# Joining the column halves of float32 matmuls and issuing them between the gate/up matmuls of another tile

### What is the reference?

```python
    # attention block: per head, over 1024 tokens
    D = jnp.exp(log_D - max_log_D)
    qk = jnp.einsum('bhsd,bhtd->bhst', qh, kh) / jnp.sqrt(jnp.float32(dh))
    C = qk * D
    normalizer = jnp.maximum(jnp.abs(jnp.sum(C, axis=-1, keepdims=True)), jnp.exp(-max_log_D))
    h = jnp.einsum('bhst,bhtd->bhsd', C / (normalizer + EPS_BACKEND), vh)
...
    # feed-forward block: H, I = 512, 1408; fp4_linear quantises both operands by blocks of 16
    gate = fp4_linear(x, w_gate)
    y = fp4_linear(x, w_up)
    h = jax.nn.silu(gate) * y
    return fp4_linear(h, w_down)
...
    x = x + _L0_xattn_ref(_layernorm(x, axis=-1), ctx_1024, ctx_1024, ...)
    x = x + _L0_ffn_ref(_layernorm(x, axis=-1), L0_ffn_w_gate, L0_ffn_w_up, L0_ffn_w_down)
```

### What was edited?

A u product no longer runs as two matmuls on the output rows 0 to 63 and 64 to 127; it is one matmul on 128 rows. The 4 Sbd products and 8 D products are so 12 matmuls where there were 24. In every turn they are issued one by one ahead of the last 12 of the 24 gate/up matmuls of the third piece, of the tile two before. The accumulation order changes from all Sbd products first to pair after pair. All semaphore waits stand ahead of the first of them. The st products, which stay in halves, move from ahead of the first down piece to behind it. The four tiles of the start-up code have the 12 products in a row, in the place where they were.

```diff
--- before.py
+++ after.py
@@ -244,7 +244,6 @@
         RT = R2[:, 3 * P:4 * P]
         WROW = bank[3][:, 0:P]
         U = [b[:, 0:HC * DA].rearrange("p (c r d) -> p c r d", r=2, d=DA) for b in (R2, R0)]
-        HALF = [slice(0, P // 2), slice(P // 2, P)]
         ST = R1[:, 0:HC * DA].rearrange("p (c d) -> p c d", d=DA)
 
         S_ = {n: sem("s_" + n) for n in (
@@ -474,12 +473,15 @@
             elif t.has(1):
                 e.wait_ge(s_h[n + 1], t.done(1))
 
+            rider = t.back(-2)
             for c in range(EC):
                 if n == 2 and c == 1 and t.has(2) and t.back(-7).live(NT):
                     pe_pick_mm(e, t.back(-7))
                 hi, lo = xqT[t.parity][:, c, :], xqT[t.parity][:, EC + c, :]
                 first, last = c == 0, c == EC - 1
                 for k, (o, x, w) in enumerate(((g, hi, wgT[0]), (y, hi, wuT[0]), (g, hi, wgT[1]), (y, hi, wuT[1]), (g, lo, wgT[0]), (y, lo, wuT[0]))):
+                    if n == 2 and c >= 2 and t.has(2) and rider.live(NT):
+                        pe_u_part(e, rider, 6 * (c - 2) + k)
                     i = e.matmul(o[:, 0:width], x, w[:, c, n0:n0 + width], start=first and k < 2, stop=last and k >= 4)
             i.then_inc(s_gu[n], 1)
 
@@ -554,30 +556,33 @@
                     i = e.matmul(gates(t)[1], pick[:, k, :], gpart[:, k, :], start=(k == 0), stop=(k == 1))
                 i.then_inc(S_["pick_mm"], 1)
 
+        def pe_u_part(e, t, k):
+
+            later = t.back(-5)
+            if k == 0:
+                if later.live(NT + 1) and later.slot % 4 == 0 and later.has(4):
+                    e.wait_ge(S_["cols"], later.quads(4))
+                if later.live(NT):
+                    e.wait_ge(S_["xT"], later.done())
+                    if later.at_start(7):
+                        e.wait_ge(S_["gr"], later.quads_of(4, 3))
+                e.wait_ge(s_Sbd[0], t.done())
+                e.wait_ge(s_Sbd[1], t.done())
+                e.wait_ge(S_["xw"], t.done())
+                e.wait_ge(S_["vc"], t.done())
+                e.wait_ge(s_C[0], t.done())
+                e.wait_ge(s_C[1], t.done())
+            c, j = divmod(k, 3)
+            o = U[c // 2][:, c % 2]
+            if j == 0:
+                return e.matmul(o.rearrange("p r d -> p (r d)"), xw[:, c, :], Sbd[:, c, :, :].rearrange("p r d -> p (r d)"),
+                                start=(c % 2 == 0), stop=False)
+            i = e.matmul(o[:, j - 1, :], D[:, j - 1, c, :], vc[t.parity][:, 2 * c + j - 1, :], start=False, stop=(c % 2 == 1 and j == 2))
+            return i.then_inc(S_["u"], 1) if k == 11 else i
+
         def pe_u(e, t):
-            later = t.back(-5)
-            if later.live(NT + 1) and later.slot % 4 == 0 and later.has(4):
-                e.wait_ge(S_["cols"], later.quads(4))
-            if later.live(NT):
-                e.wait_ge(S_["xT"], later.done())
-                if later.at_start(7):
-                    e.wait_ge(S_["gr"], later.quads_of(4, 3))
-            e.wait_ge(s_Sbd[0], t.done())
-            e.wait_ge(s_Sbd[1], t.done())
-            e.wait_ge(S_["xw"], t.done())
-            for c in range(HC):
-                o = U[c // 2][:, c % 2].rearrange("p r d -> p (r d)")
-                for half in HALF:
-                    e.matmul(o[half, :], xw[:, c, half], Sbd[:, c, :, :].rearrange("p r d -> p (r d)"), start=(c % 2 == 0), stop=False)
-            e.wait_ge(S_["vc"], t.done())
-            e.wait_ge(s_C[0], t.done())
-            e.wait_ge(s_C[1], t.done())
-            for c in range(HC):
-                for par in range(2):
-                    for half in HALF:
-                        i = e.matmul(U[c // 2][half, c % 2, par, :], D[:, par, c, half], vc[t.parity][:, 2 * c + par, :],
-                                     start=False, stop=(c % 2 == 1 and par == 1))
-            i.then_inc(S_["u"], 1)
+            for k in range(12):
+                pe_u_part(e, t, k)
 
         def pe_st_mm(e, t):
             later = t.back(-5)
@@ -654,11 +659,10 @@
                 pe_gate_mm(e, t1)
             if t8.live(NT):
                 pe_gu(e, t8, 2)
-            if t6.live(NT):
-                pe_u(e, t6)
+            if t9.live(NT):
+                pe_down(e, t9, 0)
+            if t6.live(NT):
                 pe_st_mm(e, t6)
-            if t9.live(NT):
-                pe_down(e, t9, 0)
             if t9.live(NT):
                 pe_down(e, t9, 1)
             if t1.live(NT):
```

More of the change, by code:

```diff
@@ L656, in pe_turn @@
                 pe_gu(e, t8, 2)
-            if t6.live(NT):
-                pe_u(e, t6)
-                pe_st_mm(e, t6)
             if t9.live(NT):
                 pe_down(e, t9, 0)
+            if t6.live(NT):
+                pe_st_mm(e, t6)
             if t9.live(NT):
```

### Where does the old version spend its time?

One profiled execution on the slowest core, in us unless ns is written; L12 is line 12 of the kernel. 1 busy time (PEld: TensorE's weight loads), 2 busy tenths in 40 slices (PEclk: granted clock), 3 DMA queues, 4 the chain that ended last, 5 costly groups with the idle time before them and its releaser, 6 DMA issues. The chain is left out here.

```text
span 1867.3 us, 40020 instructions
## 1 busy us (share of the span) xinstructions
PE 1752.4 (94%) x13049; PEld 970.8 (52%) x13049; DVE 1558.1 (83%) x3213; ACT 1413.9 (76%) x2943; POOL 1186.7 (64%) x1189
## 2 busy tenths in 40 slices
PE   4557999999999999999999999999999999999997
PEld 3434555555555555555555555555555555555543
DVE  8997878888887888879787888888888888889983
ACT  7766777877887787778777878787787878776653
POOL 7765666566665656666666666756665666656652
PEclk8668999999999999999999999999999999999998
DMA  6334455445444544444444444544444444444422
GB/s 216 102 86 90 118 118 130 99 122 118 115 119 106 129 103 118 122 126 105 109 126 108 122 117 118 118 114 120 117 117 105 122 125 111 118 95 112 94 65 60
DMA packets 342128, 211.66 MB, mean 113 GB/s; under 512 B 275200, under 2 KB 281856, under 8 KB 341920
## 3 DMA queue, kind: packets, MB, share of 16 engines
q1 hardware_dynamic: 341920, 209.10, 45.1%
HBM read 125.93 MB, written 17.30 MB: 77 GB/s over the span
## 5 line engine op out<-in xcount | busy, mean ns | idle before, releaser
L483 PE MATMUL bank<-wgTh,xqT 128*128 128x512 f16 (+1 forms) x1536 | 556.6, 363 | 11.3 <-DMA xqT<-xqs 11.2
L483 PE MATMUL bank<-wuTh,xqT 128*128 128x512 f16 (+1 forms) x1536 | 556.2, 362 | 0.0
L1073 POOL TENSOR_TENSOR stage<-stage,hs 128x512 f32<-128x512 f32 (+1 forms) x192 | 190.6, 993 | 415.7 <-DVE stage L1282 415.7
L608 PE MATMUL bank<-wdTh,work 128*128 128x512 f16 x704 | 268.9, 382 | 15.9 <-DMA work<-stage 15.9
L483 PE MATMUL bank<-wgTl,xqT 128*128 128x512 f16 (+1 forms) x768 | 278.0, 362 | 0.0
L483 PE MATMUL bank<-wuTl,xqT 128*128 128x512 f16 (+1 forms) x768 | 278.0, 362 | 0.0
L609 PE MATMUL bank<-wdTl,work 128*128 128x512 f16 x704 | 267.5, 380 | 0.0
L610 PE MATMUL bank<-wdTh,work 128*128 128x512 f16 x704 | 267.3, 380 | 0.0
L483 PEld LDWEIGHTS bank<-wgTh,xqT 128*128 128x128 f16 x1536 | 150.5, 98 | 170.9 <-DMA xqT<-xqs 18.0
L1126 POOL TENSOR_TENSOR stage<-stage,hinv 128x512 f32<-128x512 f32 (+1 forms) x192 | 231.4, 1207 | 8.2 <-DVE hinv L1367 8.1
L483 PEld LDWEIGHTS bank<-wuTh,xqT 128*128 128x128 f16 x1536 | 150.6, 98 | 147.6 <-issue 1.1
(11 more groups left out here) (209 smaller groups left out, 3868.2 us busy)
## 6 DMA issues: line engine op xcount, KB each, us to landing
mb<-max_dram SPq DMA_DIRECT2D x64, 512.0 KB, 4.3
x<-in_x_dram SPq DMA_DIRECT2D x64, 256.0 KB, 2.9
cf<-in_ctx_dram SPq DMA_DIRECT2D x64, 256.0 KB, 3.7
cn<-in_ctx_dram SPq DMA_DIRECT2D x64, 256.0 KB, 3.7
wb<-warp_dram SPq DMA_DIRECT2D x128, 128.0 KB, 3.2
out_dram<-ob SPq DMA_DIRECT2D x64, 256.0 KB, 3.7
xb<-in_x_dram SPq DMA_DIRECT2D x60, 256.0 KB, 2.7
work<-stage SPq DMA_TRANSPOSE x192, 3.1
```

Source lines behind the costliest of these rows:

```text
L483: i = e.matmul(o[:, 0:width], x, w[:, c, n0:n0 + width], start=first and k < 2, stop=last and k >= 4)
L608: e.matmul(DOWN[:, :], hi, wdT[0][:, c0 + c, :], start=(c0 + c == 0), stop=False)
L1073: e.tensor_tensor(blocks(hx[:, n0:n0 + w]), blocks(hx[:, n0:n0 + w]), per_block(hs2[:, n0 // BLOCK:(n0 + w) // BLOCK]), ALU.mult).then_inc ...
```

### What were the times without the change?

| what | value |
|---|---|
| time, median of 3 runs | 1869.51 us (1869.01 to 1869.76) |
| time of the profiled execution | 1869.01 us |
| span of the profiled execution | 1867.3 us |
| TensorE matmul (PE) busy | 1752.4 us, 94% |
| TensorE weight load (PEld) busy | 970.8 us, 52% |
| VectorE (DVE) busy | 1558.1 us, 83% |
| ScalarE (ACT) busy | 1413.9 us, 76% |
| GpSimd (POOL) busy | 1186.7 us, 64% |
| PE busy from 700 to 1000 us | 297.02 us at granted clock 1.00 |
| PE busy from 1000 to 1300 us | 298.46 us at granted clock 1.00 |
| PE idle from 400 to 1700 us, waiting for VectorE's state St | 5.1 us in 12 waits |
| the same, for the transposed input of gate/up by DMA | 4.5 us in 9 waits |
| the same, for the transposed input of down by DMA | 1.7 us in 2 waits |

### What was predicted before the run?

TensorE was taken to bound the steady part; Sbd 0.88, D 0.88 and exposed loads 0.4 less 1.87 us before give +0.29 us a tile, +17 us in 60 tiles, a little absorbed: 1885 us, range 1862 to 1893 us.

### What happened to the run time?

New time over old: 1.011, so slower.

The changed kernel takes 1887.66 us (median of 4 runs, 1887.36 to 1894.13) where the kernel before took 1869.32 us in the same session: 1.011 times the time before, 95% interval 1.0093 to 1.0129. It is slower by 18.3 us, 0.29 us for each of 64 tiles: a small loss, but clear of the noise. Three more runs of it are on record, at 1891.11, 1892.03 and 1892.68 us; with them the median of seven is 1891.11 us and the loss 21.8 us. The last of these is the profiled execution, with a span of 1891.0 us; it spends some 4 us more than the profile of before already ahead of the fourth tile, in start-up.

A forecast was written before the change was run, and what follows sets the result against it.

The forecast's parts named there:

- TensorE bounds the steady part: Steady part, 400 to 1600 us: TensorE busy over 297 us of every 300 us, inputs of u written several microseconds early.
- joining saves no streaming: u products on TensorE: full width streams in 0.88 us each for Sbd and D, against 0.94 and 0.93 us before.
- a 128-column load holds the load path about 105 ns: Weight loads of joined u products: 128 float32 columns, at 0.8 ns a column, estimated to occupy the load path 105 ns.
- one of two loads is exposed: D products: gate/up matmul ahead hides the first load, not the second; about 0.05 us exposed eight times, 0.4 us a tile.
- The order of the st products: Narrow st products moved behind the first down product: as many changes of width as before.
- The sum: TensorE per tile: 0.88 + 0.88 + 0.4 - 1.87 = +0.29 us; in 60 tiles +17 us, a little less as waits absorb it.
- The strongest rival: D products: second load hidden too, a full load in 58 ns; 0.1 us saved a tile, 1863 us; chance of faster 0.3.

### Why was the prediction right?

The forecast was 1885 us, slower, with 1862 to 1893 us as range; the changed kernel takes 1887.66 us as the median of four runs, 1891.11 us as that of all seven. Both lie in the range.

The main cause is the weight load of the joined D products. A D product streams 65 columns, which takes 54 ns a record at the granted clock of 1.00, but a record of 128 float32 weight columns holds the load path for about twice that (joined records in a row start 0.111 us apart), and only one load runs ahead: a record's load starts when the record before it starts. Joining the halves alone, with the products left in a row at their old place, took the D products from 0.93 to 1.83 us a tile and the kernel from 1870.3 to 1904.9 us. Issuing each product between two gate/up matmuls hides the first of its two loads and so gives about half of that back: 1.34 us a tile (8 x 0.168 us) and 1887.66 us.

Point by point:

- That TensorE bounds the steady part: nearly right. It was busy 1191 of 1200 us, but most of the 8.87 us of idle time stood in every fourth turn. The program goes in turns of one tile, and every fourth has more work for TensorE and waited for the state St and for DMA inputs. In it the change cost nothing (a mean of 29.38 us before, 29.19 us after); in the three turns between, most of them of 26.00 us before and 26.41 us after, TensorE alone sets the time. The twelve products, which now start about 2 us earlier (12 x 0.163 us), waited for nothing from 400 to 1600 us. With only the st products moved, TensorE had 0.24 us more to do in each tile, and the kernel took 2.2 us more (1872.47 against 1870.27 us), because waits for the state St (5.1 us down to 0.5 us) and for the transposed gate/up input (4.5 us to none) vanished.
- That joining saves no streaming: right. Two half-width records run side by side, so that four joined Sbd products take 0.89 us where eight halves took 0.94 us. Between float16 matmuls an Sbd product takes the same 0.22 us as in a row, so the alternation of precision costs nothing there.
- That a 128-column load holds the load path about 105 ns, read from the slope of load durations: right in size. Its own 0.8 ns a column would give 102 ns. Not every load lies on that slope: the 128-column float32 loads of the transposes by identity last 141 ns in the trace of before, and why stays open. In a row the joined D records take 0.114 us each, and the load group shows 190 ns a record after the change against 138 ns for 64 columns before, 0.81 ns a column. With 96 columns in place of 128 in six of eight D products, such a product took 0.14 us instead of 0.17 us and the kernel 1882.69 us, and three turns of four were 0.16 us shorter, which is 6 x 0.026 us. With 130 columns streamed instead of 65 a product took 0.22 us, 0.055 us more rather than the 0.108 us that the streaming adds, since the longer stream covers part of the load.
- That one of two loads is exposed, 0.05 us eight times a tile: right. Half of the D records take 276 ns and half 220 ns, 56 ns more in every product.
- The order of the st products, said to leave the number of changes of width as it was: the number is right, the cost is not zero. The gap ahead of u went, but the st products with their own gap take 0.71 us where they took 0.57 us, +0.04 us in all.
- The sum: two errors cancelled, and that is luck. +0.29 us a tile was forecast on TensorE and +0.40 us is there (2.54 us became 2.23 + 0.71 us): 0.07 us more for the twelve products, 0.04 us more for the st products. Only "a little" was taken as absorbed, and every fourth turn absorbed all of it, so that the mean period rose by 0.32 us. Times 60 tiles that is 19 us, and 18.3 us were measured over four runs, 21.8 us over seven.
- The strongest rival, a full-width load in 58 ns with nothing exposed and 1863 us, is refuted by the joined products in a row: 0.114 us a record. The reading behind it was that 32 half loads in 0.93 us mean 58 ns for a full one. In the trace of before the loads of the two halves start in pairs, 6 to 7 ns apart, and last 134 to 139 ns each: they run side by side, so a pair costs the time of one half load.

The Trainium skill, page "TensorE: Matmul & The Clock Gate", section "LDWEIGHTS (loading the stationary operand)", gives the load time as the number of weight columns over 1.2 in ns, and so 107 ns for 128 columns as an estimate. For float32 the trace agrees: joined D records in a row start 0.111 us apart. A float16 load of 128 columns lasts 98 ns in all in the trace, less than that estimate, and here the measurement decides. The Trainium skill's page "TensorEngine Tiling (Array Packing)", section "Key Properties", says that a change of the tiling mode drains the engine and that tiles can load and multiply in parallel. The trace fits both: a half-width D product between two full-width matmuls costs 0.38 us instead of 0.117 us, and no load runs ahead across the change of width; the half loads stand 29 ns apart on average (0.93 us / 32).

What stays open: why the runs of the changed kernel spread from 1887.36 to 1894.13 us, while 13 runs of the kernel before lie within 1866.37 to 1871.59 us. Its profile, of a run of 1892.68 us, lies 4 us behind that of before at the fourth tile and 7 us behind at the thirteenth, of which 9 tiles at 0.32 us explain 3 us; why its start-up is longer was not tested.

### What carries over to other kernels?

Before two half-width float32 matmuls are joined into one, compare the columns streamed with the weight columns loaded: two halves also load their weights side by side (starts 6 to 7 ns apart), and a joined product that streams 65 columns on 128 weight columns is bound by its load (0.114 us a record in a row) rather than by its stream (0.054 us). Placing such products between long matmuls hides one load for each product and no more, as a float32 product is two records with two loads. And look where TensorE's idle time stands, even at 99% busy: here it stood mostly in every fourth turn. With the st products moved alone, 0.24 us more a tile cost 2.2 us in all where a plain sum would say 14 us, though three turns of four took the full 0.25 us more.

### What was not expected of the hardware?

- A half-width product between full-width matmuls is dearer than I thought: 0.38 us for a D product and 0.48 us for an Sbd product, against 0.117 and 0.235 us in a row. Twelve of them a tile made the kernel 2042.74 us. The load of the next record, which otherwise starts one record ahead, starts only with its own record when the width changes.
- The matmul records show the wait for weights as their own duration (276 ns against 220 ns), not as idle time, and PE stays "busy": the busy share cannot tell a record that streams from one that waits for its load.
